# One PSUM bank moved from the ring that ScalarE empties to the ring that VectorE empties

## The diff under test

The lengths of the two rings are exchanged. The number of banks, the instructions and the order of the work on each engine stay.

```diff
-MXRING, STRING = 3, 4
+MXRING, STRING = 4, 3
```

## What the kernel has to compute

```python
x = L0_attn_x
xn = _layernorm(x, axis=-1)
x = x + _L0_attn_ref(xn, L0_attn_Wq, L0_attn_Wk, L0_attn_Wv, L0_attn_Wo) + _L0_ffn_ref(xn, L0_ffn_W_gate, L0_ffn_b_gate, L0_ffn_W1, L0_ffn_b1, L0_ffn_W2, L0_ffn_b2)
xn = _layernorm(x, axis=-1)
x = x + _L1_attn_ref(xn, L1_attn_Wq, L1_attn_Wk, L1_attn_Wv, L1_attn_Wo, L1_attn_bo) + _L1_ffn_ref(xn, L1_ffn_We, L1_ffn_be, L1_ffn_Wg, L1_ffn_bg)
```

## The kernel as it stood

| | |
|---|---|
| time, median of 3 | 3337.09 us (3321.36 to 3341.45) |
| profiled execution | 3337.99 us, span 3336.3 us |
| TensorE (PE) busy | 3119.1 us, 93% |
| VectorE (DVE) busy | 2358.7 us, 71% |
| ScalarE (ACT) busy | 1983.1 us, 59% |
| GpSimd (POOL) busy | 1031.3 us, 31% |
| chain that ended last | PE 74%, DVE 13%, ACT 5%, issue 5%, DMA 2%, POOL 1% |

### Profiler output for the unedited kernel

One profiled execution on the slowest core, in us unless ns is written; L12 is line 12 of the kernel. 1 busy time (PEld: TensorE's weight loads), 2 busy tenths in 40 slices (PEclk: granted clock), 3 DMA queues, 4 the chain that ended last, 5 costly groups with the idle time before them and its releaser, 6 DMA issues.

```text
span 3336.3 us, 61910 instructions
## 1 busy us (share of the span) xinstructions
PE 3119.1 (93%) x19184; PEld 1605.8 (48%) x19184; DVE 2358.7 (71%) x7192; ACT 1983.1 (59%) x4954; POOL 1031.3 (31%) x1243
## 2 busy tenths in 40 slices
PE   4899999999999999999999999999999999999998
PEld 2554544444455554544445455444445545444443
DVE  4767677777776767778776676777777767677773
ACT  1566565656666666656566655666656666556664
POOL 4115133241422414233151331514233151331512
PEclk7999999999999999999999999999999999999998
DMA  8636354363554536345374553635446364453632
GB/s 230 209 115 209 109 168 138 103 177 113 173 167 146 177 116 181 111 137 166 98 213 124 180 152 118 190 90 165 146 132 193 120 197 128 149 146 93 187 111 70
DMA packets 315430, 496.16 MB, mean 149 GB/s; under 512 B 52960, under 2 KB 227040, under 8 KB 315104
## 3 DMA queue, kind: packets, MB, share of 16 engines
q1 hardware_dynamic: 281472, 417.56, 42.2%
q0 software_dynamic: 24576, 67.14, 6.5%
q10 hardware_dynamic: 9056, 7.49, 0.9%
HBM read 344.42 MB, written 152.84 MB: 149 GB/s over the span
## 4 chain that ended last, share of the span: by engine, by line
PE 74%; DVE 13%; ACT 5%; issue 5%; DMA 2%; POOL 1%; SPq 0%; ACTq 0%; DVEq 0%; POOLq 0%
PE po L1088 14%; PE pmx L1038 12%; PE pst L1025 10%; PE pst L1072 9%; PE pmx L1156 7%; PE pst L1057 4%; PE pmx L1125 4%; DVE pmx L806 3%; DVE rmax L802 3%; PE pst L1167 3%; PE pst L1046 3%; PE pmx L1122 3%; PE pmx L1106 2%; ACT probs L652 2%; ACT oraw L681 1%
## 5 line engine op out<-in xcount | busy, mean ns | idle before, releaser
L652 ACT ACTIVATE probs<-pst 128x512 f32<-128x512 f32 (+3 forms) x3072 | 1403.8, 496 | 528.5 <-PE pst L1025 519.3
L562 POOL TENSOR_SCALAR_AFFINE_SELECT probs<-probs 128x512 f32<-128x512 f32 x512 | 326.3, 637 | 1908.8 <-ACT probs L652 1906.4
L802 DVE TENSOR_REDUCE rmax<-pmx 128x1 f32<-128x512 f32 x1024 | 668.8, 683 | 144.8 <-PE pmx L1038 137.2
L1038 PE MATMUL pmx<-k_first,qs 96*128 96x512 bf16 (+2 forms) x2048 | 676.6, 345 | 45.5 <-DVE rmax L806 14.0
L1025 PE MATMUL pst<-qs,k_first 98*128 98x512 bf16 (+3 forms) x2048 | 685.6, 341 | 2.5 <-ACT probs L652 0.7
L806 DVE CUSTOM_DVE_ANT_0 pmx<-pmx,mask,rmax 128x128 f32<-128x128 f32 (+3 forms) x1024 | 535.1, 555 | 195.7 <-PE pmx L1038 188.0
L1088 PE MATMUL po<-probs,v 128*32 128x512 f32 (+3 forms) x6144 | 657.6, 499 | 6.1 <-POOL probs L562 6.1
L806 DVE CUSTOM_DVE_ANT_0 pmx<-pmx,mask 128x128 f32<-128x128 f32 (+3 forms) x1024 | 484.0, 509 | 147.5 <-PE pmx L1038 145.5
L1038 PEld LDWEIGHTS pmx<-k_first,qs 96*128 96x128 bf16 x2048 | 199.0, 98 | 438.5 <-issue 124.0
L1038 PE MATMUL pmx<-k_second,qs 96*128 96x128 bf16 (+3 forms) x1024 | 305.7, 303 | 27.5 <-DVE rmax L806 17.1
L1025 PE MATMUL pst<-qs,k_second 98*128 98x512 bf16 (+3 forms) x1024 | 300.7, 300 | 0.0
(11 more groups left out here) (111 smaller groups left out, 3695.3 us busy)
## 6 DMA issues: line engine op xcount, KB each, us to landing
wt<-w_tiles SPq DMA_DIRECT2D x184, 513.0 KB
qk_parts<-parts SPq DMA_DIRECT2D x256, 192.0 KB, 3.7
xg<-x_slots SPq DMA_DIRECT2D x368, 128.0 KB
y_slots<-ys SPq DMA_DIRECT2D x368, 128.0 KB
wt<-w_tiles SPq DMA_DIRECT2D x184, 256.0 KB
qs<-qk_parts SPq DMA_DIRECT2D x128, 192.0 KB
qs<-qk_parts SPq DMA_DIRECT2D x128, 128.0 KB
k_first<-qk_parts SPq DMA_DIRECT2D x64, 192.0 KB, 2.9
```

What stands on the lines that cost most here:

```text
L562: pool.affine_select(out=tri, in_=tri, compare_op=ALU.is_ge, fill=0.0, base=0, pattern=[[0, GH], [1, P]], channel_multiplier=-1).then_inc( ...
L652: act.activation(probs[:, u % 2, j, 0:w], ps[:, 0:w], ACT.Exp, scale=DH ** -0.5).then_inc(st_read, 1)
L802: dve.tensor_reduce(rmax0[:, col:col + 1], src, AX_X, ALU.max).then_inc(mx_read, 1)
L1038: pe.matmul(bk[:, 0:b - a], qs[0:STACK, set_no(q, n) % QRING, j, t % HT * P:(t % HT + 1) * P], keys[0:STACK, j, 0:b - a], start=True, stop ...
```

## Forecast, written ahead of the run

The prediction took TensorE to bound the kernel: 70 us of its waits removed at VectorE's ring less 20 us added at ScalarE's is 50 us net, so 3337 - 50 = 3287 us, range 3252 to 3328 us.

## On the chip

Faster: a run takes 2.8% less time than it did.

The kernel takes 3238.31 us (median of four runs, 3237.34 to 3240.10) against 3334.51 us before (the three runs above and one more): a ratio of 0.9717 with a 95% interval of 0.9685 to 0.9748, 96 us or 2.8% faster. The prediction had the direction and not the size: 3287 us, 3252 to 3328 us.

What follows compares the result with a forecast made beforehand.

Steps and rivals of the forecast that it cites:

- TensorE bounds the kernel and its own waits decide: Whole kernel: TensorE busy for 93% of the span, with 74% of the chain of waits; its waits set the gain.
- the run-ahead that a fourth bank gives TensorE over VectorE: VectorE's ring: a fourth bank lets TensorE run one use further ahead; VectorE's reduction of one use takes 683 ns.
- the sum of 70 us removed: VectorE's ring: 55.3 us from three rows of waits and about 16 us from the projections, some 70 us gone.
- the four largest waits: TensorE's waits for banks of VectorE's ring: 31.2, 30.4, 13.0 and 11.1 us, 85.7 us together.
- The three rows of short waits: VectorE's ring: three of the four rows have no wait over 0.5 us, so all their 55.3 us should go.
- The projections' waits: VectorE's ring: 23 waits of 1.3 us each; 0.68 us off each saves about 16 us and leaves 15.
- The cost of 20 us for ScalarE's ring: ScalarE's ring with three banks: new waits only where several uses stand close together, put at 20 us.
- the second score tile behind each of 32 turns of the attention's output: ScalarE's ring: the tile waits about 0.3 us for ScalarE's read of the second turned tile, 10 us over 32 turns.
- turned inputs and values: ScalarE's ring: those behind a token tile may add as much as the score tiles' 10 us.
- some waits would come back at other releasers: TensorE: some removed waits may return as waits for other releasers; no size given.
- the range to lean upward: Forecast range of 3252 to 3328 us around 3287 us, leaning upward because some waits may come back.
- Slower, 115 us lost at ScalarE's ring against 70 saved: Late exponentials block score tiles and maxima, 0.15 us in each of 768 steps: 3382 us; slower by over 1%: chance 0.09.

## Review

### Why the prediction was right in direction and too small

**TensorE bounds the kernel and its own waits decide: right.** The prediction was 3287 us, as 70 us of waits removed less 20 us added; the kernel took 3238.3 us against 3334.5 us. The change took 115 us at the uses of VectorE's ring and gave 44 us back at those of ScalarE's; 27 us more went with stretches at half clock. These are differences between the starts of consecutive matmuls in the two profiled executions, and they add up to the 99 us between their spans.

**The main cause is the run-ahead that a fourth bank gives TensorE over VectorE.** With three banks in both rings the kernel took 3363.8 us, 0.8% more than the 3339.3 us of the kernel before measured beside it, and the change takes 2.8% less: the fourth bank on VectorE's side is worth 119 us, and the bank taken from ScalarE's side cost 24.5 us of it.

**The step that failed is the sum of 70 us removed.** It took the four largest waits in the list of TensorE's matmuls, 85.7 us, and expected 70 us of them to go. 64.8 us went, and the fourth bank was worth 119 us: the list is not the cost. First, a wait that ends before the matmul in front of it has drained is counted as busy: at the uses of VectorE's ring 69.8 us of idle time went and another 45.5 us that no row of that list had shown. That such stalls need not show stands beside the profile before, but the prediction gave them no term, and they were two fifths of what went. Second, the clock, for which the prediction had no term. In the kernel before, TensorE stood for 1.71 us ahead of the projection that starts at 716 us, and the granted clock there read 0.50 for 6.8 us. The mean clock went from 0.981 to 0.987. If the share at half clock is twice what is missing to 1, that is 127 us against 84 us at half clock, worth at most 21 us. With three banks in both rings, filling the longest waits with matmuls of constants made the kernel 12 us faster, and 9.4 of the 11.1 us between the two profiled executions lie in half-clock stretches: these stalls were paid twice.

**That 64.8 us of the list went, close to 70 us, was partly luck.** Two errors of opposite sign met. The three rows of short waits, 55.3 us, were to vanish, since no wait in them was over 0.5 us; 15.1 us of them stayed. The projections' waits, 30.4 us, were to fall by 16 us, since a bank was taken to be worth one reduction of 0.68 us to each; they fell by 24.6 us. A bank is worth the time between two reads, and that is longer where VectorE does something else in between: at the projection at 716 us the two reads end 1.95 us apart, with an instruction of 1.41 us between them, and in the changed kernel the same projection waits 0.40 instead of 1.71 us.

**The cost of 20 us for ScalarE's ring was about right, and so was half of its reason.** Taking the bank alone cost 24.5 us. The prediction expected 0.3 us at the second score tile behind each of 32 turns of the attention's output, 10 us. By the starts of the matmuls the ring's uses lost 36.4 us, part of which was won back at the other ring's uses. 31 turns have scores behind them, and their first two score tiles lost 12.9 us of it: the first by about 0.2 us, the second by 0.15 us at the place shown and by 0.28 us at every second turn. The other 10 us were expected at turned inputs and values. The values lost nothing; the experts' results lost 10.7 us, the other scores 10.9 us and the turned tiles 4.5 us, in small and hidden delays: the scores' waits in the matmuls' list grew by 3 us. My later theory, that this ring had a bank to spare, rested on the same list and fell by that run.

**That some waits would come back at other releasers was right.** TensorE's wait for ScalarE's copy of the attention's output grew from 26.5 to 32.1 us. When the projections alone were made to wait as with three banks, 69 us of the gain were lost. By starts the projections themselves lost 50.7 us then, against 34.3 us where the whole ring had three banks: part of a wait only moves. That was no reason for the range to lean upward, as it did.

**Slower, 115 us lost at ScalarE's ring against 70 saved: did not come.** It asked for 0.15 us in each of 768 steps. Delays of that size did occur, but not in every step: 44 us in all in the changed kernel, most of it at some 160 scores and 150 experts' results.

The Trainium skill's page "Trainium Kernel Development and Optimization" (Performance Expectations) warns that matmul busy time is a bad metric for how close a kernel is to roofline, because matmuls are pipelined. This case agrees that busy time misleads: the same 19,184 matmuls were busy for 3140.8 us with three banks in both rings, 3119.1 us with three for VectorE and four for ScalarE, and 3090.5 us with four and three. The Trainium skill's page "TensorE: Matmul & The Clock Gate" (A second HAM failure mode: psum-queue depth-cycling) describes a kernel whose clock swings because TensorE idles briefly again and again while it cycles through PSUM banks. This case agrees in part: its clock falls too where TensorE waits for a PSUM bank, but at the place shown behind one stall of 1.71 us, not many brief ones.

### What to carry to other kernels

A PSUM bank is worth the time between two reads, not the length of one read: compare, for each ring, the longest time for which its reader turns aside with the time in which TensorE fills the ring. (The first half is read from the one stall above; the comparison itself was not tried on another kernel.) A matmul's list of waits shows only part of what a ring costs: look at the waits of the weight loads beside it, compare the starts of the same TensorE instructions in two traces, and run the kernel with one bank fewer on one side. A long stall of TensorE can be paid twice, once as idle time and once by the clock of the stretch behind it; here this happened to 6 of 23 stalls over a microsecond in the kernel before, and to both in the changed one, so it is to be read from the clock and not assumed.

### What the runs showed of the hardware

The clock goes with much of the scatter of the kernel before: among the 13 runs beside the experiments the slowest took 3346.9 us at a mean granted clock of 0.979 and the fastest 3329.2 us at 0.984 (over the 13, time and clock correlate at -0.85).

The longest stalls of the projections, 1.7 to 2.1 us, began at a small VectorE instruction: negating 128x16 maxima (L934) took 1.41 us beside GpSimd's 1.16 us subtraction of a 128x512 tile (L568), in the timeline above, and it ended 0.03 us after that. Its median over 128 is 0.175 us. All 15 instances of 1.4 us ran beside L568, which began 0.21 us after them; 7 others, in which it began 0.15 us after, took 0.21 us. The Trainium skill's page "SBUF — State Buffer" (SBUF: two separate sides) says that VectorE and GpSimd share a port pair which one instruction holds to its end, if VectorE's instruction is of a kind that needs it. L568 alone does not fit that, since VectorE's instruction began first. But GpSimd's instruction before it (L562, 713.59 to 714.24 us) was running then, and L568 followed it without a gap; with the two taken together the 15 cases fit, and in the 7 short ones VectorE's instruction ended 0.03 us after L562. That L934 is of that kind no run shows apart from this, and whether the stall goes when GpSimd's instruction is moved was not tried.
